# The link table's 13 stores in the setup of a graph attention kernel, issued from ScalarE's queue instead of SyncE's

## The edit

The loop with the 13 stores of `link` moves from SyncE's program to the end of ScalarE's program for this stage, with the same wait for VectorE's third signal on `rows_ready` ahead of it. The source, the target and the semaphore that counts the stores stay the same, and SyncE still waits for that count at the end of the stage.

```diff
@@ @block.sync, setup
                 sp.wait_ge(rows_ready, 2)
                 sp.dma_start(d["nd"].rearrange("(c p) e -> p c e", p=P), nd16[:, :, :]).then_inc(rows_out, 16)
-                sp.wait_ge(rows_ready, 3)
-                for c in range(NC):
-                    sp.dma_start(d["link"][c * P:(c + 1) * P, :, :],
-                                 link[:, c, :].unsqueeze(1).to_broadcast([P, H, P + 1])).then_inc(link_out, 16)
                 sp.wait_ge(rows_out, 16 * 6)
@@ @block.scalar, setup
                 act.wait_ge(ps_done, 5)
                 nc.scalar.activation(m["headsel"][:, :], psum[:, 0, 128:128 + H], ACT.Copy).then_inc(sel_ready, 1)
+                act.wait_ge(rows_ready, 3)
+                for c in range(NC):
+                    act.dma_start(d["link"][c * P:(c + 1) * P, :, :],
+                                  link[:, c, :].unsqueeze(1).to_broadcast([P, H, P + 1])).then_inc(link_out, 16)
```

## The computation

```python
def gat_conv(x, src, dst, edge_attr, W, att_src, att_dst, W_e, att_e, bias, n):   # 8 heads of 32
    xp = (x @ W).reshape(-1, 8, 32)
    a_src, a_dst = einsum('nhc,hc->nh', xp, att_src), einsum('nhc,hc->nh', xp, att_dst)
    a_edge = edge_attr @ einsum('dhc,hc->dh', W_e.reshape(-1, 8, 32), att_e)
    alpha = leaky_relu(a_src[src] + a_dst[dst] + a_edge, 0.2)
    m = segment_max(alpha, dst)
    ex = exp(alpha - m[dst])
    alpha = ex / (segment_sum(ex, dst)[dst] + 1e-16)
    return segment_sum(xp[src] * alpha[:, :, None], dst).reshape(n, 256) + bias

h = gat_conv(relu(x), ..., W1, ...)
h = gat_conv(relu(h), ..., W2, ...)
x1 = layernorm(x + h + x)
# third layer: the same attention on layer_norm(x1), with a loop at each node and no edge_attr
out = layer_norm(attention + layer_norm(x1) @ W_res + bias)
x = layernorm(x1 + out + gelu(out @ ffn_w1 + ffn_b1) @ ffn_w2 + ffn_b2)
```

## Baseline

| | |
|---|---|
| median of 3 runs | 7164.59 us (7164.56 to 7170.68) |
| the profiled execution: its time, its span | 7174.73 us, 7173.0 us |
| TensorE busy, VectorE, ScalarE, GpSimd | 73%, 61%, 56%, 67% of the span |
| granted TensorE clock, mean | 0.817 |
| DMA | 983.18 MB, mean 137 GB/s |
| start of the second stage's first load | 155.54 us |

### Its profile

The page is one execution under the profiler, slowest core; times in us unless marked ns, Lnnn a source line. Parts: engine busy times, 40 slices in busy tenths (PEclk is TensorE's granted clock), DMA queues, the critical chain, the costliest instruction groups (busy, mean ns, idle before and its releaser), DMA issues. The chain is left out here.

```text
span 7173.0 us, 130890 instructions
## 1 busy us (share of the span) xinstructions
PE 5217.2 (73%) x31389; PEld 3841.4 (54%) x31389; DVE 4371.6 (61%) x11536; ACT 4015.6 (56%) x7978; POOL 4807.2 (67%) x5058
## 2 busy tenths in 40 slices
PE   2677777777777587788887888677777777777777
PEld 1455555555555455555555555455555555555666
DVE  3266666666666576666676666466666666556555
ACT  0555555555555466666666666455555555554444
POOL 1477777777777677777777777577777777776000
PEclk7888888888888788888788888777777777777899
DMA  6455555555555455555555555444445544444211
GB/s 112 123 148 148 148 148 148 147 147 148 149 148 148 121 157 154 162 156 155 157 158 157 159 157 149 116 138 138 136 138 138 139 139 138 138 139 119 61 53 46
DMA packets 508560, 983.18 MB, mean 137 GB/s; under 512 B 131573, under 2 KB 305821, under 8 KB 507850
## 3 DMA queue, kind: packets, MB, share of 16 engines
q0 software_dynamic: 242336, 683.47, 35.7%
q1 hardware_dynamic: 265514, 291.34, 13.7%
HBM read 927.02 MB, written 47.28 MB: 136 GB/s over the span
## 5 line engine op out<-in xcount | busy, mean ns | idle before, releaser
L746 POOL DMA_INDIRECT gbuf_e<-htab,src_t x4992 | 4755.9, 953 | 1789.6 <-issue 1496.9
L894 PE MATMUL psum<-gbuf_e,onehot_e 128*128 128x264 f32 (+1 forms) x9984 | 3256.6, 476 | 26.3 <-DVE gbuf_e L1013 23.0
L894 PEld LDWEIGHTS psum<-gbuf_e,onehot_e 128*128 128x128 f32 x9984 | 2221.4, 235 | 509.4 <-issue 29.4
L1013 DVE TENSOR_TENSOR gbuf_e<-gbuf_e,psum 128x1024 f32<-128x1024 f32 x1248 | 1490.8, 1214 | 86.5 <-ACT psum L781 73.1
L761 ACT ACTIVATE onehot_e<-iota,nd_t 128x128 f32<-128x128 f32 x4992 | 1488.4, 388 | 35.6 <-PE psum L894 35.2
L1024 DVE TENSOR_TENSOR acc<-acc,psum 128x264 f32 (+1 forms) x2496 | 1063.9, 426 | 433.1 <-PE psum L894 340.9
L781 ACT ACTIVATE psum<-dif_e 128x128 f32<-128x128 f32 x312 | 87.7, 281 | 1881.2 <-DVE dif_e L1088 1880.8
L900 PE MATMUL psum<-ident,alpha_e 128*128 128x128 f32 x312 | 139.6, 447 | 1358.8 <-DVE alpha_e L1043 1351.1
L1038 DVE TENSOR_TENSOR alpha_e<-psum,gbuf_e 128x128 f32<-128x128 f32 x312 | 117.0, 375 | 1374.9 <-DMA gbuf_e<-htab,src_t 1374.5
L900 PEld LDWEIGHTS psum<-ident,alpha_e 128*128 128x128 f32 x312 | 54.2, 174 | 1516.3 <-DVE alpha_e L1043 1506.7
L881 PE MATMUL psum<-a_dst,onehot_t_e 128*128 x14976 | 771.5, 170 | 23.1 <-ACT onehot_t_e L775 11.7
(11 more groups left out here) (243 smaller groups left out, 4783.0 us busy)
## 6 DMA issues: line engine op xcount, KB each, us to landing
dl_e<-nd_dram SPq DMA_DIRECT2D x312, 512.0 KB
gbuf_e<-htab,src_t POOLq DMA_INDIRECT x4992
ea_e<-in_ea_b SPq DMA_DIRECT2D x1664, 16.0 KB
link_e<-link_dram SPq DMA_DIRECT2D x312, 64.5 KB
htab<-row_e SPq DMA_DIRECT2D x98, 132.0 KB
link_dram<-link_s SPq DMA_DIRECT2D x13, 516.0 KB, 17.7
htab<-row_n SPq DMA_DIRECT2D x25, 264.0 KB
row_o<-htab SPq DMA_DIRECT2D x25, 264.0 KB
```

What stands on the lines that cost most here:

```text
L746: pool.indirect_dma_start(out=gbuf[:, M % SLOTS, t, 0:ROW], out_offset=None, in_=d["htab"][l], in_offset=bass.IndirectOffsetOnAxis(ap=m["s ...
L894: last = X.matmul(psM[:, step % BANKS, 0:W], onehot[:, M % 2, t + j, :], gbuf[:, M % SLOTS, t + j, :], start=j == 0, stop=j == J - 1)
L1013: V.tensor_tensor(rows, rows, exP[:, t, :].unsqueeze(3).to_broadcast([P, 4, H, C]), ALU.mult).then_inc(weighted, 1)
```

## Forecast, written ahead of the run

The prediction took SyncE's queue, with link stores ahead of the short loads, to bound the setup. The next stage would start at 134.0 + 1.45 = 135.4 us instead of 155.54: 7164.6 - 20.1 = 7144.5 us, range 7138 to 7156 us.

## Timing with the edit

New time over old: 0.996, so close to no change.

| | before | after |
|---|---|---|
| median of 6 runs | 7164.58 us (7158.78 to 7170.68) | 7136.91 us (7126.26 to 7141.45) |
| ratio, 95% interval | | 0.996 (0.9947 to 0.9973) |
| profiled execution: its time, its span | 7174.73, 7173.0 us | 7137.36, 7135.6 us |
| first load of the second stage | 155.54 us | 132.09 us |
| first load of the edge passes | 251.6 us | 228.3 us |

The kernel became faster by 27.7 us in the medians (the interval is 19 to 38 us). The second stage starts 23.45 us earlier (155.54 - 132.09), and the node stage between it and the edge passes keeps its length (96.1 us before, 96.2 us after), so that the edge passes start 23.4 us earlier.

The account below looks back on a forecast made before the run.

Parts of the forecast that it names:

- What bounds the setup before: Setup stage, first 155.54 us: SyncE issues link stores for 43.61 us before the short loads; VectorE waits until 132.82 us.
- No gain in the stores' own transfer: Setup: no bytes removed, DMA engines over 90% busy from about 78 to 130 us; another queue won't shorten the link stores.
- When the short loads are issued: Setup, SyncE: free at about 76 us, waits for its earlier small stores, issues the five loads some 40 us sooner.
- When the short loads land: Setup: sharing DMA engines with the link stores, the loads land between 90 and 107 us; up to 112.7 us goes unfelt.
- What ends the setup next: End of setup: VectorE ends between 111 and 128 us, so the link stores' landing at 134.0 us is the last event.
- When the stores land: Setup: last link store, issued at 116.3 us, lands some 17.7 us later; next stage starts at 135.4 us, gaining 20.1 us.
- Everything behind moves up unchanged: All stages after setup keep their length and start 20.1 us earlier, giving 7144.5 us for the kernel.
- The slower side: Setup: ScalarE's 13 issues take 4.95 us each, loads still behind them; stage ends at 180.7 us, kernel 7190 us; chance 0.03.

## Afterwards

### Why the prediction was right in its direction and too small in its size

The change made the kernel 27.7 us faster in one comparison (7164.58 to 7136.91 us) and 21.2 us in another (7156.87 to 7135.69 us). The main cause is that five short loads, for which VectorE waits, no longer stand behind 13 long stores of the `link` table in SyncE's program: VectorE goes on at 99.58 us instead of 132.82, and the setup stage ends when the stores have landed. With the stores left on SyncE and only moved behind the loads, the kernel gained 17.5 us; with the stores on ScalarE but the loads held until the stores had landed, it gained nothing (ratio 0.9999, 0.999 to 1.0008).

- **What bounds the setup before: right.** The prediction named the issue of the stores, 43.61 us on SyncE ahead of the loads, and VectorE's wait until 132.82 us. Before, the next stage's first load followed the end of VectorE's work by 1.45 us.
- **No gain in the stores' own transfer: right.** The DMA engines are busy until about 131 us before and after. The Trainium skill's page DMA: Bandwidth & Descriptors, section Issuing engines are not separate DMA queues, says that issuing from several engines saves only the sequencer's time for the issue. The trace agrees: the last store lands at 131.9 us from SyncE and at 131.1 us from ScalarE, and ScalarE's queue with the old order gained nothing. The same section calls that time usually small beside the DMA; here it was 43.61 us, since the issues were held up by the transfers ahead of them in the queue (0.822 us for the first, with only the earlier stores ahead of it, 3.691 us the median).
- **When the short loads are issued: right in kind, too early.** The prediction had them issued some 40 us sooner; it was 33.45 us (119.78 to 86.33 us), as SyncE first waited 10.5 us for the store of `nd`, which now ran beside the long stores. It cost nothing: VectorE was still done 10 us before the stores had landed (121.02 and 131.1 us).
- **When the short loads land: right.** The estimate was 90 to 107 us; VectorE had them at 99.58 us.
- **What ends the setup next: right in kind.** The prediction said the link stores' landing. SyncE's last wait of the setup is that one, 30.1 us; with that wait moved to the end of the next stage, the next stage's first load followed VectorE by 1.06 us instead of 11 us.
- **When the stores land: this step failed.** The prediction took the median time to landing of the 13 stores, 17.7 us, for the last one, issued at 116.3 us, and so had it land at 134.0 us and the next stage start at 135.4 us. But the last store landed sooner than the median one: it took 15.6 us already in the kernel before, and 14.6 us (14.0 us in another launch) in the changed kernel. The view of the DMA engines in the kernel before also shows them idle from about 131 us. Why the last one is quicker is not shown; that no more stores of the batch stand behind it would fit. The next stage followed that landing by 1.0 us, at 132.09 us, and started at 127.42 us in the other launch, where the last store was also issued 4 us sooner. That term was too late by 3.35 us (135.44 less 132.09) to 8 us, and the gain of the setup, forecast as 20.1 us, was 23.45 us.
- **Everything behind moves up unchanged: right for the node stage (96.1 and 96.2 us), not settled for the whole.** The median of 7136.91 us lies 7.6 us under the 7144.5 us forecast and 1.1 us below the range's lower end of 7138 us. Of the 7.6 us the setup explains 3.35. The other 4.2 us did not return in the second comparison, whose gain was 21.2 us: there the changed kernel took nearly the same, but the median of the kernel before was 7.7 us lower. The range left 6.5 us below the forecast, less than that. The forecast gain of 20.1 us lies inside the first comparison's interval of 19 to 38 us and near the second's 21.2 us, but the closeness is in part luck: the setup's own gain, on which the sum rests, was 23.45 us in one pair of launches, and the changed kernel's second stage started another 4.7 us earlier in the next.
- **The slower side did not come.** For it the prediction had each of the 13 issues on ScalarE take 4.95 us, some 64 us in all, and the loads still come behind them. The longest single issue on ScalarE was 6.131 us, but all 13 took 45.52 us, and the loads were there at 99.58 us, while the stores still ran, instead of behind them.

What stays open: whether ScalarE's queue adds anything over the new order alone. The second stage started at 134.59 us with all stores on SyncE and only their order changed, and at 132.09 and 127.42 us with the change, but the gains' intervals (about 11 to 25 and 12 to 28 us) overlap. What the queue can add is an earlier start: ScalarE issued the first store at 74.60 and 74.16 us, while SyncE came to it only behind the loads, at 80.21 us.

### What to carry to other kernels

Look in each issuing program for long transfers that nobody needs soon and that stand ahead of a short one that an engine is idle for: their issue time, swelled by the transfers ahead of them in the queue, is on the path though their landing isn't. Reordering inside the one program took most of the gain here (17.5 of 21.2 us); moving the long ones to an idle engine's queue is the edit that leaves the order of the rest alone. The bound on the gain here was where the long transfers themselves land, and that is read from the last transfer's own landing and from when the DMA engines go idle, not from the median time to landing.

### What the runs showed of the hardware

- **A short load pays for the long stores beside it.** From the first issue of the five loads (6.5 KB each) to VectorE's start it took 13.04 us behind the link stores in the same queue (119.78 to 132.82), 13.25 us beside them from another queue (86.33 to 99.58), and 3.25 us without them (127.72 to 130.97). SyncE waited for the store of `nd` ahead of the loads for 10.5 us (14.0 us in another launch) beside the link stores and 3.0 us without them. Another queue let the loads start earlier; it did not make them quick. The Trainium skill's page DMA: Bandwidth & Descriptors, section Queues, rings and completion order, says that each DMA engine takes turns between the queues that it has work for, a whole packet at a time; the trace agrees in that the loads neither waited for all the stores (99.58 us against 131.1 us) nor went past them freely (13.25 us against 3.25 us).
- **What holds an issuing engine is its own queue, not the busy DMA engines.** The small store of `tab` held SyncE for 4.22 us when issued behind the link stores in SyncE's queue (at 120.44 us, with only the order changed), and for 0.30 us while the link stores ran in ScalarE's queue (at 100.67 us, in the changed kernel).
- **The link stores' landing moved by 4.7 us between two launches of the same program**: the last one landed at 131.1 and at 126.4 us, and the second stage of the changed kernel started at 132.09 and at 127.42 us.
